# A twelve-block decoder on one core: order of two ScalarE steps in the wide cross attention, and order of the opening loads

## The diff under test

In a wide step, ScalarE issues its drain of the projected keys of p+4 (L1246, called from `wide_step`) ahead of the two exponentials of p+2 (L1359), instead of behind them. In the opening, the first half of x (four batches) is the first transfer; behind the constants, the first weights are cut into the key bias, the query and key weights, then (after the second half of x) the value weights and the last product's weights, each with its own semaphore. VectorE norms the first four batches by itself, inverse roots and XN included; GpSimd norms the other four and sets the phase's constant tiles later. Waits on the small rows move to where these are used.

```diff
@@ -375,7 +375,7 @@
             "picked", "placed", "tiles_known", "zero_set", "xt_full", "xt_evac", "y_ready",
             "l_zero", "l_sorted", "l_held", "l_up0", "l_up1", "l_up2", "l_down0", "l_down1", "l_down2", "l_shared",
             "l_px0", "l_px1", "l_px2", "l_py0", "l_py1", "l_back0", "l_back1", "l_back2", "l_back3",
-            "l_const", "l_x", "l_wa", "l_wb", "l_wc", "l_rb", "l_w2", "l_s0", "l_s1",
+            "l_const", "l_x", "l_xb", "l_wv", "l_wf", "l_wa", "l_wb", "l_wc", "l_rb", "l_w2", "l_s0", "l_s1",
             "l_s2", "l_s3", "l_w3", "l_gru", "l_cw", "l_h0", "l_h1", "l_gu", "l_dn", "l_ew", "l_seen", "l_expr", "l_pad", "l_score",
             "o_turn", "l_out")
         sem = {name: ctx.enter_context(nc.semaphore(name)) for name in names}
@@ -908,7 +908,14 @@
                     if ph == "A" and later == "whole":
                         wait("l_wa", 32)
                         wait("l_ctxs", 16)
+                    if ph == "A" and i == -1:
+                        wait("l_wv", 16)
+                    if ph == "A" and i == 1:
+                        wait("l_wf", 16)
+                        wait("l_small", 16 * SMALL_LOADS)
                     for r in range(4):
+                        if ph == "A" and (i, r) == (-3, 2):
+                            wait("l_wa0", 32)
                         if kind_of(ph, i - 2) == "first" and r == 0:
                             out_product(ph, i - 2)
                         if past == "first" and r == 0:
@@ -961,8 +968,6 @@
             pe.wait_ge(sem["psum_set"], 1)
             u, full_ = open_m("A", "causalT")
             nc.tensor.transpose(u[0:S, 0:S], cst("causal")[0:S, :], ident[0:S, 0:S]).then_inc(sem[full_], 1)
-            pe.wait_ge(sem["l_wa0"], 16)
-            pe.wait_ge(sem["l_small"], 16 * SMALL_LOADS)
             stream("A")
 
             def turn_all():
@@ -1352,6 +1357,8 @@
 
                 p = 8 * (i - B) + 2 * r + e
                 at_ = lambda p_: (B + p_ // 8, p_ % 8)
+                if 0 <= p + 4 < 8 * B:
+                    evacuate(kW[:, (p + 4) % 4, :], P, NK, ph, "kX", *at_(p + 4))
                 if 0 <= p + 2 < 8 * B:
                     j, u = at_(p + 2)
                     act.wait_ge(sem["peaks"], before(PEAKS, ph, j, u + 1))
@@ -1359,8 +1366,6 @@
                         last = nc.scalar.activation(Pw[:, (p + 2) % 4, jj, 0:NK], banks[0:S, 2 * (p % 2) + jj, 0:NK], ACT.Exp,
                                                     bias=peaks2[:, 0, (p + 2) % 4, jj:jj + 1], accum_out=peaks2[:, 1, (p + 2) % 4, jj:jj + 1])
                     last.then_inc(sem["sc_free"], 1)
-                if 0 <= p + 4 < 8 * B:
-                    evacuate(kW[:, (p + 4) % 4, :], P, NK, ph, "kX", *at_(p + 4))
                 if 0 <= p < 8 * B:
                     j, u = at_(p)
                     act.wait_ge(sem["t_full"], before(TILES_OF, ph, j, u + 1))
@@ -1379,6 +1384,7 @@
                     now, then = kind_of(ph, i), kind_of(ph, i + 1)
                     past, later = kind_of(ph, i - 1), kind_of(ph, i + 2)
                     if ph == "A" and i == 0:
+                        act.wait_ge(sem["l_small"], 16 * SMALL_LOADS)
                         act.wait_ge(sem["l_wa"], 32)
                         act.wait_ge(sem["y_set"], 1)
                     for r in range(4):
@@ -1422,7 +1428,6 @@
                             wide_step(ph, i, r, 0)
                             wide_step(ph, i, r, 1)
 
-            act.wait_ge(sem["l_small"], 16 * SMALL_LOADS)
             evacuate(causalT[:, :], S, S, "A", "causalT")
             stream("A")
 
@@ -1834,6 +1839,9 @@
                     if i == (-1 if ph == "C" else -3):
                         dve.wait_ge(sem["set_done"], 1 + "ABC".index(ph))
                     now, then, past = kind_of(ph, i), kind_of(ph, i + 1), kind_of(ph, i - 1)
+                    if ph == "A" and i == 1:
+                        dve.wait_ge(sem["l_small"], 16 * SMALL_LOADS)
+                        dve.wait_ge(sem["y_set"], 1)
                     for r in range(4):
                         if kind_of(ph, i - 2) == "first" and r == 0:
                             add_out(ph, i - 2)
@@ -1886,11 +1894,23 @@
             nc.vector.memset(banks[:, 6:8, 4 * S:416], 0.0).then_inc(sem["psum_set"], 1)
             settle()
             dve.wait_ge(sem["l_x"], 16)
-            for b in range(B):
+            for b in range(4):
+                last = nc.vector.bn_stats(stats[:, b, 0:6], X[:, b * D:(b + 1) * D])
+            step(last)
+            for b in range(4):
+                last = nc.vector.bn_aggr(stats[:, b, 6:8], stats[:, b, 0:6])
+            step(last)
+            inverse_root(rstd[:, 0:4], stats[:, 0:4, 7], rstd[:, B:B + 4])
+            for b in range(4):
+                last = nc.vector.tensor_scalar(XN[:, b * D:(b + 1) * D], X[:, b * D:(b + 1) * D], stats[:, b, 6:7],
+                                               rstd[:, b:b + 1], ALU.subtract, ALU.mult)
+            last.then_inc(sem["ln"], 1)
+            signal("known")
+            dve.wait_ge(sem["l_xb"], 16)
+            for b in range(4, B):
                 statistics(b)
             step(nc.vector.memset(gates4[:, :, :, :], 1.0))
             dve.wait_ge(sem["l_const"], 16)
-            dve.wait_ge(sem["l_small"], 16 * SMALL_LOADS)
             dve.wait_ge(sem["m_evac0"], 1)
             stream("A")
 
@@ -2230,7 +2250,6 @@
             def presets(ph):
 
                 step(nc.gpsimd.memset(mem[ph]["vX"], 0.0))
-                step(nc.gpsimd.memset(mem[ph]["tops"], 0.0))
                 for u in range(2):
                     head_ones = mem[ph]["vX"][:, u].rearrange("p c (h e) -> p c h e", h=H)
                     nc.gpsimd.memset(head_ones[0:120, 0:2, :, HD:], 1.0)
@@ -2257,17 +2276,19 @@
             pool.wait_ge(sem["l_const"], 16)
             for lo, hi in ((ident[:, 16:17], ident[:, 48:49]), (kone[:, :], ident[:, 80:81]), (kone[:, :], ident[:, 112:113])):
                 step(nc.gpsimd.tensor_tensor(kone[:, :], lo, hi, ALU.add))
-            presets("A")
-            pool.wait_ge(sem["l_wa0"], 16)
+            step(nc.gpsimd.memset(mem["A"]["tops"], 0.0))
+            pool.wait_ge(sem["l_wa0"], 32)
             step(nc.gpsimd.tensor_scalar(ak, wa("a_bk"), kone[:, :], None, ALU.add))
             nc.gpsimd.memset(idle_g[:, :], 0.0).then_inc(sem["set_done"], 1)
+            pool.wait_ge(sem["ln"], 1)
+            norm_group("A", 0, 1)
+            pool.wait_ge(sem["ln"], 2)
             for g in range(2):
-                norm_group("A", 0, g)
-                pool.wait_ge(sem["ln"], g + 1)
                 for b in range(4 * g, 4 * g + 4):
                     xs = X[:, b * D:(b + 1) * D]
                     last = nc.gpsimd.tensor_tensor(xs, xs, XN[:, b * D:(b + 1) * D], ALU.add)
                 last.then_inc(sem["doubled"], 1)
+            presets("A")
             pool.wait_ge(sem["l_wa"], 32)
             step(nc.gpsimd.tensor_scalar(yq, wa("y_bq"), 0.25, None, ALU.mult))
             step(nc.gpsimd.tensor_scalar(yk, wa("y_bk"), kone[:, :], None, ALU.add))
@@ -2295,6 +2316,7 @@
                 norm_group("C", 0, g)
             pool.wait_ge(sem["set_open"], 1)
             presets("C")
+            step(nc.gpsimd.memset(mem["C"]["tops"], 0.0))
             step(nc.gpsimd.memset(vS.rearrange("p b (j e) -> p (b j) e", j=4)[:, :, HD:], 1.0))
             nc.gpsimd.memset(idle_g[:, :], 0.0).then_inc(sem["set_done"], 1)
             for g in range(2):
@@ -2308,11 +2330,18 @@
             def load(dst, name, s, n=16):
                 sp.dma_start(dst, dram[name]).then_inc(sem[s], n)
 
+            x_halves = [(X[:, 4 * g * D:4 * g * D + 4 * D].rearrange("s (b d) -> s b d", b=4), dram["x"][4 * g:4 * g + 4].rearrange("b s d -> s b d"))
+                        for g in range(2)]
+            sp.dma_start(*x_halves[0]).then_inc(sem["l_x"], 16)
             load(const[:, :], "const", "l_const")
-            sp.dma_start(X[:, :].rearrange("s (b d) -> s b d", b=B), dram["x"].rearrange("b s d -> s b d")).then_inc(sem["l_x"], 16)
             n = Count(sp, sem)
             first_end = WA["x_wq"][0]
-            sp.dma_start(arena[:, 0:first_end], dram["WA"][:, 0:first_end]).then_inc(sem["l_wa0"], 16)
+            wv_at, wf_at, bk_at = (WA[name][0] for name in ("a_wv", "a_wf", "a_bk"))
+            sp.dma_start(arena[:, bk_at:first_end], dram["WA"][:, bk_at:first_end]).then_inc(sem["l_wa0"], 16)
+            sp.dma_start(arena[:, 0:wv_at], dram["WA"][:, 0:wv_at]).then_inc(sem["l_wa0"], 16)
+            sp.dma_start(*x_halves[1]).then_inc(sem["l_xb"], 16)
+            sp.dma_start(arena[:, wv_at:wf_at], dram["WA"][:, wv_at:wf_at]).then_inc(sem["l_wv"], 16)
+            sp.dma_start(arena[:, wf_at:bk_at], dram["WA"][:, wf_at:bk_at]).then_inc(sem["l_wf"], 16)
 
             def row_of(name):
```

## The computation

```python
x = x + _L0_attn_ref(_layernorm(x, axis=-1), L0_attn_Wk, L0_attn_bk, L0_attn_Wv, L0_attn_bv, L0_attn_Wf, L0_attn_bf)
...
x = x + _L2_xattn_ref(_layernorm(x, axis=-1), ctx_512, L2_xattn_Wq, L2_xattn_Wk, L2_xattn_Wv, L2_xattn_Wo, L2_xattn_bo)
```

## Baseline

| | |
|---|---|
| median of 3 runs | 3356.46 us (3343.63 to 3372.39) |
| profiled execution | 3355.4 us, span 3353.6 us |
| TensorE (PE) busy | 2989.9 us, 89% of the span |
| VectorE (DVE) busy | 1463.8 us, 44% |
| ScalarE (ACT) busy | 742.3 us, 22% |
| GpSimd (POOL) busy | 215.6 us, 6% |
| mean granted TensorE clock | 0.94 |

### Profiler output for the unedited kernel

How to read it: one execution, slowest core, us unless ns; L and a number is a source line. 1 busy time by engine, 2 the same in 40 slices (tenths; PEclk the granted TensorE clock), 3 DMA queues, 4 the chain that set the end, 5 groups by cost and what they waited for, 6 DMA issues and landing times.

```text
span 3353.6 us, 62701 instructions
## 1 busy us (share of the span) xinstructions
PE 2989.9 (89%) x25725; PEld 1713.2 (51%) x25725; DVE 1463.8 (44%) x3531; ACT 742.3 (22%) x1835; POOL 215.6 (6%) x393
## 2 busy tenths in 40 slices
PE   5878889789978888899979979999999999999587
PEld 3554456579754444555545643444444444444277
DVE  3645345311256455400365432455555555555622
ACT  2331133211122444311013411111111111111110
POOL 3001110020201000000200000000000000000011
PEclk9889989699989999899979969999999999999799
DMA  4000000359300000401000048000000000000086
GB/s 141 1 1 1 12 9 2 127 187 330 124 26 1 1 1 1 136 32 44 1 1 1 2 124 251 16 17 21 20 17 19 20 16 21 21 17 20 29 278 209
DMA packets 78764, 192.77 MB, mean 57 GB/s; under 512 B 32478, under 2 KB 54731, under 8 KB 67180
## 3 DMA queue, kind: packets, MB, share of 16 engines
q1 hardware_dynamic: 74524, 184.17, 16.9%
q0 software_dynamic: 4096, 6.57, 0.7%
HBM read 161.29 MB, written 29.39 MB: 57 GB/s over the span
## 4 chain that ended last, share of the span: by engine, by line
PE 78%; DVE 11%; ACT 5%; issue 3%; POOL 2%; DMA 1%; another core or an unknown queue 0%; SPq 0%; POOLq 0%; DVEq 0%; ACTq 0%
PE banks L1154 31%; PE banks L979 8%; PE banks L816 4%; PE banks L539 4%; PE banks L1122 3%; PE banks L710 3%; PE banks L1043 2%; PE banks L1182 2%; PE banks L492 2%; PE banks L1055 2%; PE banks L838 2%; ACT arena L1359 2%; PE banks L856 1%; DVE peaks L1809 1%; PE banks L666 1%
## 5 line engine op out<-in xcount | busy, mean ns | idle before, releaser
L1154 PE MATMUL banks<-arena 128*32 128x384 f32 x12800 | 1032.2, 486 | 1.1 <-DVE arena L2069 1.1
L1154 PEld LDWEIGHTS banks<-arena 128*32 128x32 f32 x12800 | 431.9, 110 | 601.6 <-issue 599.6
L1493 ACT ACTIVATE arena<-arena 128x256 f32<-128x256 f32 x200 | 83.2, 416 | 753.8 <-DVE arena L2081 753.8
L2081 DVE TENSOR_TENSOR arena<-banks,arena 128x256 f32<-128x256 f32 x200 | 84.9, 424 | 294.5 <-PE banks L1154 294.5
L979 PE MATMUL banks<-arena 128*128 128x400 f32 x512 | 172.5, 499 | 1.5 <-DVE arena L2031 0.8
L816 PE MATMUL banks<-arena 128*100 128x256 f32 x512 | 149.0, 449 | 18.1 <-ACT arena L1417 5.4
L539 PE MATMUL banks<-XNT,arena 128*128 128x400 f32 x384 | 147.3, 525 | 8.3 <-ACT XNT L1246 3.7
L1235 ACT ACTIVATE arena<-banks 128x512 f32<-128x512 f32 (+2 forms) x120 | 68.6, 572 | 385.7 <-PE banks L1043 153.8
L710 PEld LDWEIGHTS banks<-arena 32*121 32x121 f32 x1536 | 106.9, 198 | 62.6 <-ACT arena L1337 46.9
L979 PEld LDWEIGHTS banks<-arena 128*128 128x128 f32 x512 | 97.1, 190 | 76.8 <-DVE arena L2031 1.4
L1693 DVE TENSOR_REDUCE arena<-banks 100x4 f32<-100x1444 f32 x64 | 106.3, 1661 | 63.6 <-PE banks L666 63.3
(11 more groups left out here) (310 smaller groups left out, 4032.7 us busy)
## 6 DMA issues: line engine op xcount, KB each, us to landing
arena<-fc SPq DMA_DIRECT2D x22, 1024.0 KB, 6.7
arena<-pj SPq DMA_DIRECT2D x22, 1024.0 KB, 5.2
arena<-gu SPq DMA_DIRECT2D x21, 1024.0 KB, 7.2
arena<-whh SPq DMA_DIRECT2D x32, 384.0 KB, 11.7
arena<-dn SPq DMA_DIRECT2D x21, 512.0 KB, 5.2
arena<-xw SPq DMA_DIRECT2D x408, 24.0 KB
xw<-arena SPq DMA_DIRECT2D x6, 1536.0 KB, 7.6
arena<-hh SPq DMA_DIRECT2D x16, 512.0 KB, 3.3
```

What stands on the lines that cost most here:

```text
L1154: last = nc.tensor.matmul(banks[32 * j:32 * j + 32, 2 * c + i, 0:384].rearrange("p (g n) -> p g n", g=3), hT[:, 1 - i, 32 * ub:32 * ub + 3 ...
L1493: nc.scalar.activation(rz[:, c, :], pre[:, c, :], ACT.Sigmoid).then_inc(sem["rz_done"], 1)
L2081: nc.vector.tensor_tensor(pre[:, c, :].rearrange("p (g n) -> p g n", g=2), banks[:, 2 * c + i, 0:2 * P].rearrange("p (g n) -> p g n", g=2) ...
```

## A guess before measuring

It took a loop of latencies through scores, maxima, exponentials and key drain to bound the wide steps, with TensorE bounding afterwards. Wide steps 30 us plus opening 10 us gave 3356 - 40 = 3316 us, 8 times in 10 between 3298 and 3338.

## On the chip

The edit saved 1.7% of the run time.

The changed kernel takes 3295.36 us (median of 4 runs, 3287.82 to 3303.37) against 3353.62 us for the kernel before (4 runs, 3343.63 to 3372.39: the three known ahead of the change and one more). The ratio is 0.9831, 95% interval 0.9806 to 0.9856: faster by 58 us, and by 48 to 65 us with the interval.

A forecast was written before the change was run, and what follows sets the result against it.

The forecast's parts named there:

- the 1.2 us of exponentials leave TensorE's loop: Wide steps: with the key drain issued first, its bank comes free about when the maxima end, taking 1.2 us off the loop.
- the exponentials then start some 0.3 us later, with slack: Wide steps: ScalarE's exponentials start some 0.3 us later, harmlessly, as their weights are turned only two steps on.
- of 48 us of idle time in the wide steps at most some 30 come back: Wide steps: TensorE, then the bound, regains at most some 30 of 48 us idle, about 0.5 us in each of 64.
- The allowance of 18 us for head, tail and gaps: Wide steps: the rest of 48 us idle beyond some 30, put down to head, tail and semaphore gaps and not regained.
- TensorE first works near 12 us instead of 26 us: Opening: with half of x first and VectorE norming it, TensorE starts near 12 us instead of 26.01 us, 14 us earlier.
- the first exponentials still wait for GpSimd's signal near 40.5 us: Opening: ScalarE's first exponentials, before at 50.86 us, still wait for GpSimd's signal at 40.46 us; gain about 10 us.
- The risk that it named: Wide steps and opening: later exponentials become the loop, last weights' signal eats the opening's gain; some 20 us slower, chance 0.05.

## Looking back

### Why the gain was forecast in the right place and too small

The main cause of the 58 us, worth 44 of them, is one wait. In the wide cross attention, TensorE's open products share two PSUM banks, and in three of four steps one of them is held by a sum over four steps. So the projection of the next values has to wait until ScalarE has drained the projected keys from the other one. ScalarE had this drain (0.37 us in the chain of waits) queued behind two exponentials (1.20 us), which themselves wait for row maxima; TensorE stood idle for 47.5 of 313.4 us in this stretch. With the drain issued first, the idle time is 6.1 us, and the stretch takes 269.2 us. With that edit alone the kernel took 3303.62 us against 3347.37 us, 44 us less (28 to 60 us with the interval), and its wide steps 269.1 us. With the exponentials left as early as before and the drain given to VectorE, the kernel took 3309.79 us, 38 us less: it is not the place of the exponentials that matters, but the release of the bank.

Point by point:

- The forecast that the 1.2 us of exponentials leave TensorE's loop: right. The chain of waits after the change runs on TensorE alone through the steps looked at.
- That the exponentials then start some 0.3 us later, with slack: right, 0.25 us, and no TensorE instruction waits for them.
- That of 48 us of idle time in the wide steps at most some 30 come back, about 0.5 us in each of 64 steps, the rest being head, tail and semaphore gaps: this is the step that failed, by its size. 41.4 us of idle time came back (47.5 to 6.1 us), and 2.8 us of recorded busy time besides, 44.2 us in all. The allowance of 18 us for head, tail and gaps was taken from no row; 6.1 us was left. The rows that give the size were those of idle time by releaser: in the kernel before, the drain of the keys ended 35.3 us ahead of the value projection, 5.0 us ahead of the product with the values and 1.1 us ahead of the key projection, 41.4 us together. After the change, all the waits of these three groups fell from 41.6 to 1.2 us, by 40.4 us; that the sum of 41.4 us is also the whole idle time that came back is in part luck. Nor was it spread evenly: 35.3 us stood ahead of 27 of the 42 value projections, about 1.3 us each. The single step from which the forecast read the wait was one of the others: there TensorE stood 0.39 us ahead of the product with the values, and its value projection did not wait. And the forecast put the clock at nothing: of the 2.8 us of busy time, 1.5 us were a fall of the granted clock to its lower level right behind a wait of 2.08 us, which went with the waits.
- That TensorE first works near 12 us instead of 26 us: right for its first work on x, 12.05 us. No row gave the 12 us ahead of the change; it was an estimate.
- That the first exponentials still wait for GpSimd's signal near 40.5 us, so that the opening gains about 10 us: the step holds in the trace, where the signal comes at 40.64 us and the exponentials start at 40.91 us instead of 50.86 us. Timed alone, the opening gave 7 us (3340.76 against 3347.37 us; 3 to 11 us with the interval). In the trace part of the lead is lost at a lower clock: in the stretch that ends with the wait for the signal the granted clock was 0.76, a mix of its two levels, and 0.79 in the work behind it, against 0.91 and 0.86 in the same work before. The work behind it took 32.39 us instead of 30.54 us, 1.85 us more, with TensorE busy 2.12 us longer and idle no longer. What became of the lead later, and so why the timed gain is 7 us, stays open.
- The risk that it named, that the later exponentials become the loop and cost some 20 us, did not come about.

The parts timed alone add up to 51 us (44 + 7). The whole change gave 58 us, with an interval of 48 to 65 us, so the 7 us between them lie within what the runs can tell. The parts were measured beside a kernel before at 3347.37 us (14 runs), the whole beside one at 3353.62 us (4 runs); against 3347.37 us the whole would have gained 52 us. The miss of the forecast that the traces explain is the 14 us in the wide steps.

The windows of the kernel after in the opening, while ScalarE waits and behind it (window, us, busy us of PE, PEld, DVE, ACT and POOL, then granted clock, DMA share, GB/s):

```profile
27.42:40.91 13.49, 7.99 (x92) 5.06 (x92) 6.43 (x6) 0.01 (x1) 7.57 (x12) 0.76 0.73 310
40.91:73.30 32.39, 27.07 (x176) 16.20 (x177) 17.54 (x25) 11.33 (x20) 0.00 (x0) 0.79 0.00 1
```

and the windows with the same work in the kernel before:

```profile
41.80:50.86 9.06, 7.41 (x92) 4.66 (x92) 6.42 (x6) 0.00 (x1) 0.00 (x0) 0.91 0.01 2
50.86:81.40 30.54, 24.95 (x180) 14.61 (x177) 17.52 (x25) 11.34 (x20) 0.00 (x0) 0.86 0.00 1
```

The Trainium skill, in "Perfetto Trace Analysis", section "Optimization Strategy", says that the same gap repeating on the engine that should be saturated can mean too little SBUF or PSUM for the next tile. The trace agrees: the gap was a wait for a PSUM bank, and it went from 35.4 to 0.8 us when the bank came free sooner. The same page, section "Identifying the Most-Contended Engine", calls the busy share of matmuls a poor measure of the distance to the roofline, since pipelined instructions look smaller in the trace. Between a TensorE that waits and one that works back to back this trace shows little of that: in the wide steps the busy time was 265.9 and 263.1 us, a difference of 1%, about half of it the fall of the clock, and a matmul of the value projection took 629 and 628 ns on average. How far either is from the roofline, no run here shows.

### What to carry to other kernels

When an engine's queue drains a PSUM bank that TensorE needs next, put that drain ahead of work whose result is needed only later, or give it to an engine that is free at that moment. Size such a change by adding the idle times of the bounding engine that the moved instruction itself ended (here 35.3 + 5.0 + 1.1 = 41.4 us; the waits of these three groups fell by 40.4 us), after making sure that no other engine then sets the step; do not take off an allowance for gaps that no row shows. An earlier start is worth only as much as the next late signal on the path lets through: here 14 us became 10 us at the first exponentials.

### What the runs showed of the hardware

The granted clock differs between runs in stretches whose code is the same. With the drain on VectorE and the opening untouched, the profiled execution had a clock of 0.79 from 440 to 680 us of the span and reached its first wide exponential at 1081.0 us (it took 3335.05 us, the longest of five runs); the kernel before, with the same instructions up to there, had 0.86 in that window and reached it at 1061.9 us. The window with the drain on VectorE:

```profile
440.00:680.00 240.00, 207.91 (x2116) 144.45 (x2115) 105.46 (x182) 71.38 (x120) 7.65 (x18) 0.79 0.10 37
```

and in the kernel before:

```profile
440.00:680.00 240.00, 207.94 (x2186) 144.87 (x2185) 109.08 (x200) 76.20 (x129) 10.62 (x21) 0.86 0.15 53
```

TensorE was busy as long in both, and fewer matmuls were recorded at the lower clock (2116 against 2186). So here the wide steps' own length compares well from one trace to the next (269.2 and 269.1 us), and the time at which they begin does not; a gain of 7 us has to be timed in repeated runs.

In the wide steps the clock went with the waits. In both traces with the drain behind the exponentials it fell for some 3 us right behind a wait of 2.08 us (0.55 from 1090.38 to 1094.04 us in the kernel before, 0.52 from 1070 to 1073 us with the opening alone changed). In the three traces with an earlier drain (the whole change, the order alone, the drain on VectorE) it stayed at 1.00 throughout.
